# A delta rule's triangular inverses as products of one factor per level, two tiles at a time, with transposed outputs projected in the same stage

**Trace summary.** How to read it: one execution, slowest core, us unless ns; L and a number is a source line. 1 busy time by engine, 2 the same in 40 slices (tenths; PEclk the granted TensorE clock), 3 DMA queues, 4 the chain that set the end, 5 groups by cost and what they waited for, 6 DMA issues and landing times. The chain is left out here.

```text
span 1398.3 us, 30269 instructions; the slowest of 8 cores (1375.1 to 1398.3 us)
## 1 busy us (share of the span) xinstructions
PE 1224.3 (88%) x12630; PEld 704.8 (50%) x12630; DVE 983.1 (70%) x1741; ACT 622.3 (45%) x1186; POOL 374.2 (27%) x351
## 2 busy tenths in 40 slices
PE   4997477999997975999999999996699779999996
PEld 2333266998886643433333333334477333555555
DVE  5999556776765466888999888804783875677754
ACT  3011242000002353567888888883575015555433
POOL 2456417202101143221211111101000561244442
PEclk9777587999996875889999999997699889999998
DMA  6000000000001414111000000003300391000000
GB/s 171 0 0 0 18 0 1 4 4 3 4 3 33 53 26 78 37 24 25 2 2 2 2 2 2 1 2 98 88 1 2 82 202 52 20 1 1 1 2 4
DMA packets 23832, 36.88 MB, mean 26 GB/s; under 512 B 6832, under 2 KB 19248, under 8 KB 22160
## 3 DMA queue, kind: packets, MB, share of 16 engines
q1 hardware_dynamic: 22256, 32.97, 10.6%
q0 software_dynamic: 1440, 1.98, 0.9%
HBM read 17.82 MB, written 0.13 MB: 13 GB/s over the span
## 5 line engine op out<-in xcount | busy, mean ns | idle before, releaser
L1691 DVE TENSOR_REDUCE caq_most<-caq_s 128x2 f32<-128x1024 f32 (+3 forms) x320 | 321.6, 1060 | 45.6 <-PE caq_s L1518 26.7
L1607 ACT ACTIVATE caq_pt<-caq_s 128x512 f32<-128x512 f32 (+3 forms) x640 | 299.1, 535 | 79.0 <-PE caq_s L1545 57.7
L1560 PE MATMUL caq_pv<-caq_pt,ca_vh 128*9 128x256 f32 (+2 forms) x2176 | 173.9, 392 | 0.6 <-ACT caq_pt L1607 0.5
L1537 PE MATMUL caq_s<-ca_qs,ca_ks 64*128 64x512 bf16 (+3 forms) x640 | 139.7, 360 | 13.5 <-ACT caq_pt L1607 7.7
L1512 PE MATMUL caq_s<-ca_ks,ca_qs 64*128 64x512 bf16 (+3 forms) x640 | 122.6, 371 | 8.9 <-PEq L40 4.9
L2675 POOL TENSOR_TENSOR ahead_room<-ahead_room 128x512 f32<-128x512 f32 x56 | 77.6, 1385 | 122.8 <-ACT ahead_room L2654 122.8
L2683 DVE TENSOR_REDUCE bas_most<-bas_s 128x2 f32<-128x1024 f32 x64 | 78.3, 1224 | 44.5 <-PE bas_s L2516 44.5
L1668 POOL TENSOR_TENSOR caq_rden<-caq_sums,caq_minus 128x16 f32<-128x16 f32 x16 | 46.5, 2905 | 221.8 <-ACT caq_sums L1628 221.8
L2654 ACT ACTIVATE ahead_room<-bas_s 128x1024 f32<-128x1024 f32 x64 | 65.6, 1024 | 89.0 <-PE bas_s L2534 89.0
L1512 PEld LDWEIGHTS caq_s<-ca_ks,ca_qs 64*128 64x128 bf16 x640 | 32.7, 95 | 109.5 <-DVE caq_most L1691 56.3
L1537 PEld LDWEIGHTS caq_s<-ca_qs,ca_ks 64*128 64x128 bf16 x640 | 49.5, 95 | 66.3 <-ACT caq_pt L1607 54.1
(11 more groups left out here) (418 smaller groups left out, 2432.4 us busy)
## 6 DMA issues: line engine op xcount, KB each, us to landing
ba_kT<-ahead_v SPq DMA_DIRECT2D x16, 256.0 KB, 5.0
ba_kT<-ahead_room SPq DMA_DIRECT2D x16, 256.0 KB, 5.1
ca_qs<-ca_parts SPq DMA_DIRECT2D x42, 64.0 KB
ahead_v<-in_ba_cos SPq DMA_DIRECT2D x4, 512.0 KB, 14.6
ahead_v<-in_ba_sin SPq DMA_DIRECT2D x4, 512.0 KB, 14.7
ca_ks<-ca_parts POOLq DMA_DIRECT2D x24, 64.0 KB, 5.1
ca_ks<-ca_parts SPq DMA_DIRECT2D x24, 64.0 KB
bak_w<-in_ba_w SPq DMA_DIRECT2D x8, 192.0 KB, 4.2
```

The lines of the kernel that those rows point to most:

```text
L1537: mm = nc.tensor.matmul(s2[job % RING][:, lo:CH], ks[half(h), 2 * q + a, k * P:(k + 1) * P], qs[half(h), 2 * q + a, c * CH + lo:(c + 1) * ...
L1560: mm = nc.tensor.matmul(pv[h * VW:h * VW + USED, lo:hi], vh[:, k, HEADS * q + h, :], pt[n % SLOTS][:, h, lo:hi], start=k == 0 and lo == 0, ...
L1607: nc.scalar.activation(pt[n % SLOTS][:, 2 * a + h, lo:CH], s2[job % RING][:, lo:CH], ACT.Exp, scale=scale).then_inc(S("emptied"), 1)
L1691: nc.vector.tensor_reduce(most[b % 2][:, 2 * a:2 * a + 2, i, k:k + 1], s1[u % UNITS][:, :, 0:T_.width(u)], AX.X, ALU.max).then_inc(S("max" ...
```

**Timings so far.**

| | before |
|---|---|
| time, median of 3 runs | 1420.89 us (1401.44 to 1459.22) |
| the profiled execution's own time | 1400.1 us |
| its span on the slowest core (core 5) | 1398.3 us |
| spans of the 8 cores | 1375.1 to 1398.3 us |
| granted clock, mean of each core | 0.888 to 0.927 |
| TensorE busy / VectorE / ScalarE / GpSimd | 88% / 70% / 45% / 27% of the span |
| start of the chain stage to the end of the output stage | about 231 to 445 us |

**Computes.**

```
H, d, C = 4, 32, 64                                  # heads, head size, chunk; 32 chunks
A0 = -where(strict, einsum('bnid,bnjd->bnij', wk, wk) * L, 0)
A = inv(eye(C) - A0)                                 # unit lower triangular, 64x64, per head and chunk
intra = where(strict, einsum('bnid,bnjd->bnij', rk, wk) * L, 0)
rk_g, wk_g = rk * gp, (wk * gp_tail).T
def step(S, ...):                                    # one after the other over the 32 chunks
    v_new = A_i @ v_i - (A_i @ wk_i) @ S
    o_i = rkg_i @ S + intra_i @ v_new
    S = gamma_C * S + wkg_i @ v_new
    return S, o_i
return out + (alpha * o) @ Wr.T
```

**Modification.** One level now needs two products. `factor` is I plus or minus the masked block part of the level; `pair` holds the accumulated inverse blocks (32 columns a head) beside the transposed factor (64 columns a head), so that one product of 96 columns a head advances both. Groups are pairs of tiles. ScalarE copies the wide results, VectorE masks the narrow ones. Gram products of the next pair, the chain of the previous pair, its transposed outputs and their projection are issued between levels (tables `BEGIN`, `END`, `READ`, `PROJECT`, `GRAM`). The state product is done per head, straight to the diagonal blocks.

```diff
-    GROUP = 4
-    WARM_FIRST, WARM = 64, 16
+    PAIR = 2
+    WARM_FIRST = 64
+    WIDE = D + HALF
...
+        BEGIN = {(0, 1): 0, (1, 1): 1, (2, 1): 2, (3, 1): 3}
+        END = {(1, 0): 0, (2, 0): 1, (3, 0): 2, (4, 0): 3}
+        READ, PROJECT = {(2, 0): 0, (4, 0): 1}, {(3, 1): 0, (5, 1): 1}
+        GRAM = {(2, 1): 0, (4, 1): 1}
...
# TensorE: the Gram products
-                    for h in range(H):
-                        for q in range(2):
-                            mm = nc.tensor.matmul(gram[n][rows(q), h, :], wkm[n][:, h, rows(q)],
-                                                  rkT[:, t * P + q * HALF:t * P + (q + 1) * HALF + 1], start=True, stop=True)
+                    for q in range(2):
+                        at = q * HALF
+                        mm = nc.tensor.matmul(gram[rows(q), :, :], rkT[:, t * P + at:t * P + at + HALF], wkm[t % 2][:, :, at:at + HALF + 1],
+                                              start=True, stop=True)
# TensorE: the levels
-                    mm = both(first[n], mt[n], A[n])
-                    mm.then_inc(R("pma"), 1)
-                    pe.wait_ge(R("ma"), count(g, s, n))
-                    if s < LEVELS - 1:
-                        both(first[n], AT[n], ma[n])
-                    mm = both(second[n], ma[n], AT[n])
-                    mm.then_inc(R("pa"), 1)
+                    if s < LEVELS - 2:
+                        mm = both(pairs[n][:, :, 0:WIDE], now, two)
+                    elif s < LEVELS - 1:
+                        mm = both(pairs[n][:, :, 0:D], now, two[:, :, 0:D])
+                    else:
+                        pe.wait_ge(R("blocks"), t + 1)
+                        mm = both(squares[n], now, inverse_blocks[n])
+                    mm.then_inc(R("a"), 1)
                     if s < LEVELS - 1:
+                        both(squares[n], two[:, :, transposed], now).then_inc(R("b"), 1)
# TensorE: the chain
-                    nc.tensor.matmul(outs[rows(q), 0:P], rkg[:, t, rows(q)], state[:, :], start=True, stop=False).then_inc(R("read"), 1)
+                    for h in range(H):
+                        nc.tensor.matmul(outs[head(h), q, 0:HALF], state[head(h), head(h)], rkg[head(h), t, rows(q)], start=True, stop=False)
...
-                    nc.tensor.matmul(ds[q][:, 0:P], wkg[rows(q), t, :], vn[t % 2][rows(q), :], start=True, stop=True).then_inc(R("ds"), 1)
+                        mm = nc.tensor.matmul(ds[head(h), head(h)], wkg[rows(q), t, head(h)], vn[t % 2][rows(q), head(h)], start=True, stop=True)
...
+                def within(t):
+                    for h in range(H):
+                        for q in range(2):
+                            mm = nc.tensor.matmul(outs[head(h), q, 0:HALF], vn[t % 2][rows(q), head(h)], intra[t % INTRA][rows(q), h, :],
+                                                  start=False, stop=True)
+                def project(t, grams_issued):
+                    pe.wait_ge(R("out"), t + 1)
+                    pe.wait_ge(R("intra"), grams_issued)
+                    if t:
+                        pe.wait_ge(R("x"), t)
+                    nc.tensor.matmul(z, ot[t % 2][:, :], wr[:, :], start=True, stop=True).then_inc(R("z"), 1)
# ScalarE
+                    if s < LEVELS - 2:
+                        act.wait_ge(R("a"), count_a(g, s, n))
+                        nc.scalar.activation(pair[n][(s + 1) % 2][:, :, :], pairs[n][:, :, 0:WIDE], ACT.Copy).then_inc(R("pair"), 1)
# VectorE
-                    tt(ma[n][:, :, :], first[n], halves[:, s, :].unsqueeze(1).to_broadcast([P, H, HALF]), ALU.mult).then_inc(R("ma"), 1)
-                    if s < LEVELS - 1:
-                        tt(A[n][:, :, :], A[n][:, :, :], first[n], ALU.subtract).then_inc(R("A"), 1)
-                    tt(AT[n][:, :, :], AT[n][:, :, :], second[n], ALU.subtract).then_inc(R("AT"), 1)
+                    if s < LEVELS - 1:
+                        dve.wait_ge(R("b"), count_b(g, s, n))
+                        tt(factor[n][:, :, :], squares[n], signed[:, s, :].unsqueeze(1).to_broadcast([P, H, HALF]),
+                           ALU.mult).then_inc(R("factor"), 1)
-                    tt(added[:, :], ds[c % 2][:, 0:P], blk[:, :], ALU.mult).then_inc(R("added"), 1)
# the stage "dro" (transposes, scaling, Wr, residual over all 16 tiles) is removed
-        with Stage(nc, "dro") as R:
...
```

More of the change, by code:

```diff
@@ L1999, in state_chain @@
         vn = [R.sb(f"vn{n}", [P, P]) for n in range(2)]
[L2000 to L2006, removed]
@@ L2007, in state_chain @@
-        rows = lambda q: slice(HALF * q, HALF * (q + 1))
-        count = lambda g, s, n: ((LEVELS - 1) * g + s - 1) * GROUP + n + 1
-        count_A = lambda g, s, n: ((LEVELS - 2) * g + s - 1) * GROUP + n + 1
-        along = lambda g, s: [2 * GROUP * (g - 1) + 2 * (s - 1) + n for n in range(2)] if g and s < LEVELS - 1 else []
+        ot = [R.sb(f"ot{n}", [P, P]) for n in range(2)]
+        xu = R.sb("xu", [P, NT, P])
+        state = R.sb("state", [P, P])
+        wkm = [R.sb(f"wkm{n}", [P, H, P + 1]) for n in range(2)]
@@ new lines, in state_chain @@
+        narrow = [R.ps(f"narrow{n}", [P, CH]) for n in range(PAIR)]
+        wide = [R.ps(f"wide{n}", [P, CH]) for n in range(PAIR)]
+        gram_bank, step, outs = R.ps("gram_bank", [P, CH]), R.ps("step", [P, CH]), R.ps("outs", [P, 2, CH])
+        z = gram_bank[:, H * (HALF + 1):H * (HALF + 1) + P]
+        gram = gram_bank[:, 0:H * (HALF + 1)].rearrange("p (h j) -> p h j", h=H)
+        squares = [x[:, 0:H * HALF].rearrange("p (h j) -> p h j", h=H) for x in narrow]
+        turned = [x[:, H * HALF:H * HALF + P] for x in narrow]
@@ new lines, in state_chain @@
+        pairs = [x[:, :].rearrange("p (h j) -> p h j", h=H) for x in wide]
+        ws, ds = step[:, 0:P], step[:, P:2 * P]
+        rows = lambda q: slice(HALF * q, HALF * (q + 1))
+        head = lambda h: slice(D * h, D * (h + 1))
+        transposed = slice(D, WIDE)
+        count_a = lambda g, s, n: (LEVELS * g + s) * PAIR + n + 1
+        count_b = lambda g, s, n: ((LEVELS - 1) * g + s) * PAIR + n + 1
+        count_pair = lambda g, s, n: ((LEVELS - 2) * g + s) * PAIR + n + 1
+        BEGIN = {(0, 1): 0, (1, 1): 1, (2, 1): 2, (3, 1): 3}
@@ L2022, in _ @@
                 one = eye[:, :].unsqueeze(1).to_broadcast([P, H, HALF])
[L2023 to L2036, removed]
+                heads_apart(0)
@@ new lines, in _ @@
+                heads_apart(1)
+                identity = eye_quarter[:, :].unsqueeze(1).to_broadcast([P, H, D])
+                for n in range(SLOTS):
+                    pool.tensor_tensor(first_pair[n][:, :, 0:D], identity, identity, ALU.mult).then_inc(R("identity"), 1)
+                for t in range(NT):
+                    k = t % SLOTS
+                    pool.wait_ge(R("nx"), t + 1)
+                    pool.tensor_tensor(first_factor[k][:, :, :], one, first_factor[k][:, :, :], ALU.add).then_inc(R("first_factor"), 1)
+                    pool.wait_ge(R("nt"), t + 1)
+                    pool.tensor_tensor(first_pair[k][:, :, transposed], one, first_pair[k][:, :, transposed], ALU.add).then_inc(R("first_pair"), 1)
+                    if t + 2 < NT:
+                        heads_apart(t + 2)
+                    if t % 2:
+                        pool.tensor_tensor(xu[:, t - 1:t + 1, :], X[:, t - 1:t + 1, :], U[:, t - 1:t + 1, :], ALU.add).then_inc(R("xu"), 1)
@@ L2084, in turn, with level @@
-                def turn(t):
-                    pe.wait_ge(R("cv"), t + 1)
-                    nc.tensor.transpose(bank[t % GROUP][:, H * HALF:H * HALF + P], cv[t % SLOTS][:, 1, :, :].rearrange("p h d -> p (h d)"), ident[:, :]).then_inc(R("turned"), 1)
-                def chain_start(c):
+                def level(g, s, n):
+                    t = PAIR * g + n
+                    if s == 0:
+                        now, two = first_factor[t % SLOTS], first_pair[t % SLOTS]
+                        if t == 0:
+                            pe.wait_ge(R("identity"), SLOTS)
+                        pe.wait_ge(R("first_factor"), t + 1)
+                        pe.wait_ge(R("first_pair"), t + 1)
+                        if g:
+                            pe.wait_ge(R("blocks"), t - PAIR + 1)
+                    else:
+                        now, two = factor[n], pair[n][s % 2]
+                        pe.wait_ge(R("factor"), count_b(g, s - 1, n))
+                        if s < LEVELS - 1:
+                            pe.wait_ge(R("pair"), count_pair(g, s - 1, n))
+                    if s < LEVELS - 2:
[6 more added lines that the diff above has]
+                    mm.then_inc(R("a"), 1)
+                    if s < LEVELS - 1:
+                        if s == 0 and g:
+                            pe.wait_ge(R("nwk"), t - PAIR + 1)
+                        both(squares[n], two[:, :, transposed], now).then_inc(R("b"), 1)
@@ new lines, in last @@
+                def last(g):
+                    for n in range(PAIR):
+                        t = PAIR * g + n
```

(106 more changed lines are left out.)

207 lines of the change are left out of this document (57 added, 150 removed).

**Predicted.** TensorE was taken to bound the stage of inverses and state chain. Winning 14 us in levels, 12 us in the tail and 7 us in outputs, about 33 us, from near 1410 us gave 1377 us, 8 times in 10 between 1352 and 1402.

**Outcome.** Change in run time: -2.8%.

| | before | after |
|---|---|---|
| time, median of 4 runs each | 1415.35 us (1401.44 to 1459.22) | 1366.01 us (1357.12 to 1369.73) |
| ratio, after to before | | 0.9721 (95% interval 0.9671 to 0.9771) |
| profiled execution, slowest core's span | 1398.3 us | 1355.3 us |
| whole stage, median of the 8 cores | 213.3 us | 177.4 us |
| its first instruction to the first product of the levels | 9.3 us | 7.5 us |

The forecast was 1377 us in 1352 to 1402 us. The kernel is 2.8% faster. The ratio and its interval use fast runs alone, since in some executions the cores of a die show a lower granted clock and take longer; so it is not the quotient of the two medians. The last four rows were read on every core from the first and last starts of each tile's instructions.

A forecast was written before the change was run, and what follows sets the result against it.

The forecast's parts named there:

- the forecast's sum for the stage: Stage of inverses and state chain with its outputs: 14 us, 12 us and 7 us won, together about 33 us.
- The levels: Levels of the inverses: about 10.2 us per tile, begun about 3 us earlier, ending near 398 instead of 412.8 us.
- the other tile's 1.2 us per level covers one mask and its hand-over: In the levels, two tiles alternate: one's 1.2 us per level hides the other's masking operation of 0.42 us plus hand-over.
- The terms of a tile: TensorE work per tile: products 6.4 us, Gram near 1 us, chain near 2.2 us, making 9.6 us; stalls add 0.6 us.
- A tile's Gram products: Gram products per tile in steady running: stay near 1 us, from 4.13/4 before, though wide ones now.
- The product of 32 columns: In a tile's levels, the one batched product with 32 columns was put at 0.3 us.
- The stalls: Waits at the end of each pair of tiles: 0.6 us, added to 9.6 us for about 10.2 us per tile.
- the chain with its turn and projection: State chain's TensorE work per tile beside the levels, turn and projection included: near 2.2 us.
- The danger named, 1 us of waiting per level and pair: Levels waiting for ScalarE's copy and VectorE's mask: 48 us lost, about 1425 us; slower by over 2%: 0.05.
- The tail and the output stage: Stage's end: tail from 23.7 to 11 us, 12 us won; output stage from 9.5 to 2 us, 7 us won.
- the price of a chunk in the tail: Tail: eight chunks took 23.7 us at clock 0.57, one tile every 6.06 us; the four remaining take 11 us.

**Why the prediction was right, and where its sizes were off.**

The forecast was 1377 us from a base near 1410 us, 33 us less; the measured medians are 1415.35 and 1366.01 us, ratio 0.9721 (0.9671 to 0.9771). The stage itself, from its first instruction to the next layer's first statistics, went from 213.3 to 177.4 us, that is 35.9 us. So the forecast's sum for the stage was 3 us short; the rest of the distance to 1366.01 us lies in the base and outside the stage, which the forecast did not treat.

- **The levels.** Forecast: about 10.2 us a tile and the levels' end 14 us earlier in all. Measured: 10.4 us a tile (20.8 us from pair to pair, against 47.36 us for four tiles before), levels 171.8 to 161.0 us and the prologue 9.3 to 7.5 us, together 12.6 us. The step that carried it, that the other tile's 1.2 us per level covers one mask and its hand-over, is seen in the trace of the first pair: 2.25 us a level, 0.66 + 0.46 us for each tile, with no wait on TensorE.
- **The terms of a tile: partly luck.** A tile's Gram products were put at 1 us, from a row of the kernel before at a granted clock of 0.50. At full clock they took 0.51 us before and 0.59 us after, so the wide form of them won nothing. The product of 32 columns was put at 0.3 us and took 0.46 us. The stalls were put at 0.6 us at the end of each pair, which is 0.3 us a tile, but 0.6 us was added to each tile; by its own terms the sum was 9.9 us. Measured, the levels' products fill 7.3 us of a tile where their issue times come to 6.4 us, so about 1 us a tile goes to gaps between them; the chain with its turn and projection was put at 2.2 us and took 2.4 us. The Gram term set too high and the stalls set too low nearly cancel, and that the sum came within 0.2 us of the measured 10.4 us is luck.
- **The danger named, 1 us of waiting per level and pair.** It did not come with the new form, in which a level has one hand-over to VectorE. With the old three-product levels put into the new schedule it did: a level of a pair took 3.41 us and the stage 209.3 us, 31.9 us more. The kernel as a whole was then 0.9977 of before. With one of those products left out, so that TensorE had less work than in the changed kernel (5.1 against 6.4 us a tile), the levels still took 165.5 us against 161.0 us. So it is not the number of products. It is the mask in the middle of a level, followed by two subtractions, that a pair does not hide; the hand-overs as such were not separated from VectorE's additional operations, behind which the mask has to queue.
- **The tail and the output stage: mis-sized.** Forecast: 12 us and 7 us, 19 us in all, from a tail of 11 us and 2 us behind it. Measured: 32.1 to 8.9 us, 23.2 us. The step of the sum that failed is the price of a chunk in the tail, taken from the old tail at a granted clock of 0.50 (6.06 us for two chunks) and scaled only a little. At that clock a chunk now takes 1.86 us in place of 3.03 us, and at full clock, at which the first two of the four still ran, 1.51 us in place of 2.06 us. The state product goes per head straight to the diagonal blocks, so that no masking operation stands between it and the state's update (alone in the kernel before this made it 2.57 us at 0.50, from 405.18 to 415.44 us for four chunks), and the first product of a chunk no longer waits for the output copy.
- **What the forecast gave no term of its own** is that per-head state product: it was inside a chain of "near 2.2 us" a tile. Alone in the kernel before it takes 10.0 us off the stage (203.3 us; whole kernel 0.9946, interval 0.9906 to 0.9987), and taken out of the changed kernel it puts 12.4 us on: 6.2 us because the product holds TensorE 0.42 us in place of 0.20 us in each chunk beside the levels, 3.6 us from five state updates of 1.07 us beside a GpSimd operation, and 2.7 us in the tail.
- **The outputs** transposed and projected in the chain's own stage are worth 5.6 us net: with the old output stage put back the end was 8.8 us longer and the levels 3.2 us shorter. **Four chunks at the end in place of eight** are worth 2.5 us net; 5.5 of 7.9 us only moved.

The main cause of the outcome is the one-factor form of a level together with the pairs that it allows. The rest of the change without it (pairs, Gram products ahead, projection inside, per-head state product) stood at 209.3 us, 4.0 us under the 213.3 us of before and 6.0 us worse than the kernel before with the per-head product alone (203.3 us). With it the stage is at 177.4 us, 31.9 us less. In steady running a tile took 11.8 us with the old levels in groups of four, 12.3 us with the old levels in pairs and 10.4 us with the new levels in pairs. The parts undone one by one (31.9, 12.4, 5.6 and 2.5 us) sum to 52.4 us and not to 35.9, since the old levels suffer in pairs what they did not in groups of four; they must not be added. Pairs without one of the other parts, and the new levels in groups of four, were not tried.

About 7 us of the 43 us between the two profiled spans lie outside the stage, in layers that the change leaves alone. In the same stretch of the causal attention, 115 to 155 us behind the stage's end, the granted clock was 0.81 in the profile before and 1.00 after:

```profile
560.00:600.00 40.00, 37.25 (x475) 18.67 (x471) 33.20 (x39) 22.14 (x61) 12.46 (x18) 0.81 0.20 42
```

```profile
525.00:565.00 40.00, 35.23 (x481) 17.93 (x483) 35.15 (x42) 24.85 (x67) 12.50 (x18) 1.00 0.22 42
```

That is not the change's doing as far as the traces show: on the four cores of the profile before whose clock was higher (0.908 to 0.927), the time outside the stage was 1161 to 1178 us, and after it is 1168 to 1178 us on all eight; only the other four cores before (0.888 to 0.891) spent 1183 to 1185 us there. In the later runs the kernel with the output stage put back was 26.5 us below before (1363.31 against 1389.76 us) with a stage 30.3 us shorter, so nothing outside the stage is needed to explain it there.

**What to carry to other kernels.**

When a loop is bounded by TensorE and hands its results to another engine and back, count the hand-overs in a row per level before choosing how many tiles to keep in flight: here one hand-over with an operation of 0.42 us was hidden by one other tile's 1.1 us of products, and two in a row, with three such operations, were not, even with less to compute on TensorE. Look too at what stands ahead of the awaited operation in its engine's order. Where a product's result is masked to diagonal blocks, try making it block by block: here that halved TensorE's hold and took the mask out of the serial chain. Before a row becomes a price in a forecast, read the granted clock of its stretch: a Gram product and a tail chunk were both priced from stretches at 0.50. Work taken from a tail into a stage that TensorE bounds comes back in part: 3.2 of 8.8 us and 5.5 of 7.9 us here.

**What the runs showed of the hardware.**

- A batch of sixteen instructions of 64x64 squares took 0.46 us with 64 moving columns and 0.46 us with 32 (250.61 to 251.07 us by their weight loads, after the change), but 0.66 us with 96, all at full clock. The forecast had 0.3 us for the 32-column one. The Trainium skill, "TensorEngine Tiling (Array Packing)", section "Instruction Overhead", says that a matmul with one column has the same latency as one with 60; the trace agrees as far as it goes, between 32 and 64 columns.
- A tile's Gram products took 0.51 us as sixteen instructions with 65 moving columns and 0.59 us as four with 260, both at full clock: fewer and wider instructions were not cheaper.
- Eight instructions of 64x32 squares that make the four diagonal blocks held TensorE 0.20 us, the two instructions of 64x128 that make the full product 0.42 us, both at full clock. The Trainium skill, "TensorEngine Tiling (Array Packing)", section "Key Properties", says that different squares of the array can load and multiply in parallel. The trace is in line with it (eight rows of about 0.21 us each lie within 0.26 us), but no run here separates it from the smaller number of columns, 32 in place of 128.
- VectorE's update of the state took 1.07 us while GpSimd multiplied from SBUF, in five of 32 chunks, against 0.35 us in the others, when both its tensors came from SBUF; with one of them in PSUM it averaged 0.338 us over 28 chunks in the changed kernel. The Trainium skill, "SBUF — State Buffer", section "Who interferes with whom", says that a VectorE instruction with two SBUF inputs contends with a GpSimd instruction that reads SBUF, one waiting for the other; the rows agree (all five began 0.13 us behind a GpSimd multiplication of 1.05 us and ended 0.15 us behind it).
